# Zero matmuls moved: five per attention entry in place of ten, three in each of the first four node groups of a graph block

## What was changed

In `phase_sum` two zero operands are added, and TensorE runs three zero matmuls of 128x512 into the next OT bank in each of the groups 0 to 3 of every block but the first. The wait for that bank moves from group 4 to group 0. In `phase_gat` the zero matmuls ahead of t1, t4 and t5 go from 3, 3 and 4 to 2, 1 and 2.

```diff
+        zw = sbt(ph, "zwc", [128, 128], BF16)
+        zm = sbt(ph, "zmc", [128, CH], BF16)
...
             ch(e.memset(wt[:, :, :], 0.0))
+            ch(e.memset(zw[:, :], 0.0))
+            ch(e.memset(zm[:, :], 0.0))
...
+            def warm(bank):
+                for _ in range(3):
+                    e.matmul(bank[:, :], zw[:, :], zm[:, :], start=True, stop=True)
...
                     for x in due(j, es):
                         entry(x)
-                    if b and j >= 4 and 2 * (j - 4) < NB:
+                    if b and j == 0:
+                        wait(e, s_ot, w0 // DW)
+                    if b and j < 4:
+                        warm(OT[(b + 1) % 2])
+                    elif b and 2 * (j - 4) < NB:
                         if j == 4:
                             wait(e, s_ev, w0 + 2)
-                            wait(e, s_ot, w0 // DW)
                         apply((b + 1) % 2, 2 * (j - 4), min(NB, 2 * (j - 3)))
...
-                warm(MT[q], 3)
+                warm(MT[q], 2)
...
-                warm(PT[q], 3)
+                warm(PT[q], 1)
...
-                warm(SR[q], 4)
+                warm(SR[q], 2)
```

## What the kernel has to compute

```python
def _gcn_conv(x, src, dst, W, b, num_nodes):
    h = x @ W
    ...
    msg = h[src] * norm[:, None]
    out = jnp.zeros((num_nodes, h.shape[1]), h.dtype).at[dst].add(msg)
    return out + b

def _gat_conv(x, src, dst, W, att_src, att_dst, b, num_nodes, heads):
    ...
    e = a_src[src] + a_dst[dst]
    e = jnp.where(e > 0, e, NEG_SLOPE * e)
    m = jax.ops.segment_max(e, dst, num_segments=num_nodes)
    ex = jnp.exp(e - m[dst])
    den = jax.ops.segment_sum(ex, dst, num_segments=num_nodes)
    alpha = ex / den[dst]
    msg = h[src] * alpha[:, :, None]
    out = jnp.zeros((num_nodes, heads, C), h.dtype).at[dst].add(msg)
    return jnp.mean(out, axis=1) + b
```

## The kernel as it stood

| what | value |
|---|---|
| median of 3 executions | 7669.29 us |
| profiled execution, own time | 7689.06 us |
| its span | 7687.2 us |
| its mean granted TensorE clock | 0.91 |
| TensorE busy | 6184.6 us (80%) |
| VectorE busy | 4859.7 us (63%) |
| GpSimd busy | 3815.7 us (50%) |
| ScalarE busy | 2666.0 us (35%) |
| attention: copies of P (L1822), one per entry | 408 |
| attention: zero matmuls into SR, MT, PT (L1833) | ten per entry |

### Its profile

The page is one execution under the profiler, slowest core; times in us unless marked ns, Lnnn a source line. Parts: engine busy times, 40 slices in busy tenths (PEclk is TensorE's granted clock), DMA queues, the critical chain, the costliest instruction groups (busy, mean ns, idle before and its releaser), DMA issues. The chain is left out here.

```text
span 7687.2 us, 171732 instructions
## 1 busy us (share of the span) xinstructions
PE 6184.6 (80%) x41839; PEld 4956.8 (64%) x42094; DVE 4859.7 (63%) x13894; ACT 2666.0 (35%) x5907; POOL 3815.7 (50%) x3975
## 2 busy tenths in 40 slices
PE   4888888888888888867767775888888888888885
PEld 4888888888888888636655663555555555555554
DVE  5666666666666666665555545566666666666667
ACT  1333333333333333212222223344444444434445
POOL 3454555545455555115555551555555555555552
PEclk7999999999999999977878886999999999999997
DMA  5444444444444444321111111222222222222221
GB/s 133 108 111 108 111 109 110 111 108 111 108 108 111 111 109 111 90 80 37 39 39 39 39 36 31 41 40 41 41 41 41 40 41 41 40 40 40 41 40 43
DMA packets 608472, 541.38 MB, mean 70 GB/s; under 512 B 307553, under 2 KB 485930, under 8 KB 608081
## 3 DMA queue, kind: packets, MB, share of 16 engines
q0 software_dynamic: 126192, 261.30, 14.3%
q1 hardware_dynamic: 356874, 163.66, 9.4%
q10 hardware_dynamic: 125272, 115.10, 5.8%
HBM read 517.22 MB, written 22.31 MB: 70 GB/s over the span
## 5 line engine op out<-in xcount | busy, mean ns | idle before, releaser
L520 POOL DMA_INDIRECT G<-Atab,meta x1616 | 1528.8, 946 | 1528.0 <-DVE EE L555 820.6
L1676 POOL DMA_INDIRECT Gt<-TAB,metat x1632 | 1571.3, 963 | 1332.8 <-remote 565.2
L659 PE MATMUL S<-oh,EE 128*128 128x64 f32 x6464 | 816.5, 279 | 213.5 <-DVE acc L586 107.8
L659 PEld LDWEIGHTS S<-oh,EE 128*128 128x128 f32 x6464 | 771.0, 194 | 279.1 <-DVE acc L586 151.9
L1166 POOL DMA_INDIRECT Gc<-XS,metac x672 | 650.2, 968 | 573.1 <-PE Sc L1336 303.6
L624 ACT COPY BS<-BK 128x512 f32<-128x512 f32 x404 | 237.1, 587 | 1851.1 <-PE BK L669 1631.5
L680 PE MATMUL S<-ohl,BS 128*128 128x64 f32 x6464 | 786.1, 274 | 6.3 <-issue 3.7
L680 PEld LDWEIGHTS S<-ohl,BS 128*128 128x128 f32 x6464 | 777.5, 196 | 13.3 <-issue 11.9
L555 DVE TENSOR_TENSOR EE<-Z,G 128x512 f32<-128x512 f32 x404 | 279.4, 691 | 771.2 <-remote 751.1
L1833 PE MATMUL SR<-zm,zw 128*128 128x512 bf16 x1531 | 435.4, 395 | 356.5 <-ACT P L1822 323.6
L641 PE MATMUL Z<-WB,ZR 128*128 128x128 f32 x3232 | 512.9, 303 | 123.1 <-issue 122.5
(11 more groups left out here) (277 smaller groups left out, 11813.2 us busy)
## 6 DMA issues: line engine op xcount, KB each, us to landing
mm<-MM ACTq DMA_DIRECT2D x404, 256.0 KB
ZR<-in_eft SPq DMA_DIRECT2D x404, 128.0 KB
dstb<-in_lin SPq DMA_DIRECT2D x404, 128.0 KB
Gt<-TAB,metat POOLq DMA_INDIRECT x1632
G<-Atab,meta POOLq DMA_INDIRECT x1616
ad<-ADT SPq DMA_DIRECT2D x816, 0.2 KB
WB<-Btab SPq DMA_DIRECT2D x404, 32.0 KB
Gc<-XS,metac POOLq DMA_INDIRECT x672
```

Of the source, the lines that this page charges most:

```text
L520: e.indirect_dma_start(G[:, k, s, :], None, Atab, bass.IndirectOffsetOnAxis(ap=meta[:, k, s:s + 1], axis=0)).then_inc(l_g[k], 16)
L659: mm = e.matmul(S1[:, a * W:(a + 1) * W], lhs, rhs, start=(s == 0), stop=(s == 3))
L1676: e.indirect_dma_start(G[:, k, s, :], None, TAB, bass.IndirectOffsetOnAxis(ap=meta[:, k, s:s + 1], axis=0)).then_inc(l_g[k], 16)
```

## Expected

It took TensorE's round, looped through ScalarE's copy of P, to bound the attention entries, with GpSimd next. 7669 us less 350 (attention) and 20 (graph), with some 50 given back, made 7350 us; range 7210 to 7620 us.

## Measured

The kernel now needs 4.7% more time.

The changed kernel takes 8040.82 us (median of 8 executions, 8004.17 to 8072.77) against 7674.94 us (8 executions) for the kernel before, run beside it. The ratio is 1.0469, 95% interval 1.0444 to 1.0493: slower by 366 us. The profiled execution took 8032.36 us, with a span of 8030.5 us.

The account below looks back on a forecast made before the run.

Parts of the forecast that it names:

- what sets an attention entry's 6.51 us: Attention phase: a TensorE loop through ScalarE's copy of P; five zero matmuls fewer save 0.85 us per entry, 350 us.
- The GpSimd limit: Attention phase, next limit: four gathers of 0.962 us with 0.30 us between, 5.05 us per entry; at most 1.46 us gain.
- The clock: Attention phase: granted clock holds at 0.97, as TensorE stays busy about 4.4 us in 5.6, nearly the same share.
- The 50 us for slower recovery after stalls: Whole kernel: some 50 us given back in the sum to slower recovery after the stalls.
- The slower rival: Attention phase: clock falls for half the entries, mean 7.2 us against 6.51 us, about 7900 us; slower by over 0.2%: 0.16.
- The graph part: Graph phase: twelve zero matmuls per block fill TensorE's gap; up to 60 us back over 20 blocks, counted as 20 us.

## Looking back

### Why the prediction was wrong

It forecast 7350 us, faster; the kernel took 8040.82 us, slower by 366 us and far outside the range. In the attention phase an entry is 512 edges: GpSimd gathers their rows with four indirect DMAs (a burst), TensorE works through steps t5 to t1 of entries of different age (a round), and ScalarE's copy of P opens the next round. The end of t5 frees a gather slot.

- **The step that failed: what sets an attention entry's 6.51 us.** The prediction held that ScalarE's copy of P starts when TensorE has come to the end of its round, so that five zero matmuls fewer make a shorter round and a shorter entry, by 0.85 us. The end of the round and the start of the copy only fell together. The matmuls that the copy needs had ended 1.9 us before it (5778.61 against 5780.51 us), and their signal was raised only when GpSimd's burst of four gathers was over. The entry was set by GpSimd: 4.71 us of gathers, 1.16 us to the copy of P, 0.62 us to the next gather. TensorE's round had slack, and the zero matmuls filled it: with five fewer, a burst of four still took 6.69 us to the next burst, as before.
- **The main cause of the measured loss: bursts of eight gathers in place of four, behind which TensorE's signals are held.** With fewer zero matmuls ahead of it, t5 can end 2.42 us after a burst's first gather, not 2.90 us, and its signal then mostly gets out while the burst runs: of 110 bursts in which it ended within 2.6 us, 87 went on to eight gathers, and in the kernel before, in 322 bursts of four, it never ended before 2.8 us. GpSimd then goes straight on to eight gathers, and TensorE's other signals are held behind them, up to 8.7 us. TensorE, VectorE and ScalarE stand, TensorE's clock falls to half, and the next t5 ends 5.02 us after the copy of P in place of 3.11 us. Such a burst took 17.32 us to the next one, where two of four take 13.4 us. There were 94 bursts of eight in place of 2, which comes to some 370 us (an estimate); the attention phase grew from 2757 to 3091 us. By the same medians the low clock, 1.9 us of the 3.9 us, has about half of that and the held signals the rest.
- **What experiments show of it.** With the attention part alone the kernel took 8033.35 us: the whole loss. With bursts of eight forced on the kernel before, all ten zero matmuls in place, it took 8676.18 us, TensorE stood over 2.5 us in 201 places after 30, and the clock fell to 0.78. With the change and a pause that left no burst over four, it took 7868.39 us, and what was left of the loss was mostly the pause. That the earlier end of t5 starts a long burst is read from the traces; no run moved it alone.
- **The GpSimd limit.** It was put at 5.05 us per entry, four gathers and the gaps between them. The loop also holds the pause in which the signals come out, so it was at 6.5 us already, and the 1.46 us of room were none. VectorE was put about as high, but was busy 385 of 600 us, 4.2 us per entry.
- **The clock.** The forecast that it holds was wrong: 0.80 where it was 0.97. It mostly fell as a consequence: 120 of 130 low stretches begin in or just after a stop of over 2.5 us. Some share of its own may be left to the zero matmuls: with an added wait of GpSimd for the end of TensorE's round, the changed kernel had 805 us at the low clock and the kernel before 353 us, and in both about half of the low stretches or more began without such a stop. Yet the changed kernel was the faster of the two, 7767.66 against 7852.57 us. The working of this step was also off: 505.66 of 600 us is 5.5 us of an entry, and less 1.3 us that is 4.2 us, not 4.4 us. The 50 us for slower recovery after stalls had no row under them.
- **The slower rival** named 7900 us through a clock that falls for want of work; its own numbers, 0.7 us more for 408 entries, give 7950 us. The direction and the low clock came true, but the clock followed stops that the rival did not have in it. So where it comes near the measured time, that is luck.
- **The graph part** was counted as 20 us of gain. Alone it measured a ratio of 1.0008 (0.9996 to 1.0021), no gain. The low clock did shrink, from 472 to 383 us over the blocks, which is worth at most 45 us, and the zero matmuls took 75 us of TensorE.

### What to carry to other kernels

When a consumer starts long after the work it needs has ended, look for what else ended just before it starts, on every engine, before taking the last busy engine for the limit; here ScalarE and VectorE started within 0.01 us of each other, behind GpSimd's burst. Filler work on one engine can be a pacemaker for another: before it is taken out, ask what will then come earlier, and what that sets going. A loop that issues gathers back to back needed a pause here in which other signals get out, and its length mattered: the kernel before had 1.8 to 1.9 us between bursts, and 2.3 us made each entry 0.4 us longer.

### What the runs showed of the hardware that was not expected

- While GpSimd issues indirect gathers without a pause, most semaphores raised by TensorE are held: a median of 2.87 us for t5 in the kernel before, up to 8.7 us in the kernel after, and released in order about 1.2 us after a burst of four gathers, 1.8 to 2.0 us after one of eight. VectorE and ScalarE raised theirs within 0.02 us in every trace, as far as it holds them.
- Whether a signal is held goes by how long the burst has run when the matmul ends: in the first 1.5 us nearly all signals come at once (308 of 314 in the two kernels), later than 3.5 us nearly none (3 of 1457), and in between some. Why was not tried.
- SyncE's own instructions slow down in the same stretches: from 5704.97 to 5709.30 us of the kernel after they begin 0.70 to 0.75 us apart, with one gap of 1.43 us. What the two share was not tried, and stays open.
